# A two-layer metaformer on one core: a fifth gelu tile, another order of the small loads, and the last expert's share centred by accumulation

### Which function is being tuned?

```python
x = x + conv0(ln_c(x))          # per image: softmax attention over positions, plus a linear map
t = tokens(x)
xn = ln_t(t)                    # 8 experts, top 2 of the router, weights renormalised
y  = stack([gelu((xn * ln_g[e] + ln_b[e]) @ W1[e] + b1[e]) @ W2[e] + b2[e] for e in range(8)])
t  = t + sum over the two chosen experts of weight * y
x = x + codebook_projection(ln_c(x))
t = ln_t(tokens(x))
w = t @ wr + br                 # keep the KEEP = 127 tokens of greatest w
t = tokens(x) + where(kept, (gelu_tanh(t @ w1 + b1) @ w2 + b2) * w, 0)   # in outline
```

### What was edited?

Five `hbuf` tiles in place of four. On SyncE's queue the loads of `wr`, `ln_g` and `ln_b` stand ahead of the first half of `W1`, and that of `b1L` comes last. The centring of chunk 3 starts when 31 of the 32 expert additions are done, and two matmuls more add the centred share of the last expert from `gated`, while GpSimd adds it to `X` as well, after the first two matmuls have read `X`. VectorE waits for each half of a cast rather than for both. `res` is the same buffer as `mw`. The step lists of the four engines are written anew; shown here are the last line or lines of three of them.

```diff
-    HB = 4
+    HB = 5
...
-        wsel, mw, res = (per_chunk(n, [P, N]) for n in ("wsel", "mw", "res"))
+        wsel, mw = (per_chunk(n, [P, N]) for n in ("wsel", "mw"))
+        res = mw
...
                 sp.dma_start(dst[:], twice(w)).then_inc(attn_w_in, 16)
+            for r, v in ((R_WR, wr.rearrange("c o -> o c")), (R_G, ln_g), (R_LB, ln_b)):
+                n = v.shape[0]
+                sp.dma_start(rows[r:r + n, :].rearrange("r (g c) -> r g c", g=G), twice(v)).then_inc(rows_in, 16)
             load_w1(sp, 0)
             sp.dma_start(rows[R_B1:R_B1 + UNITS, :], ...).then_inc(rows_in, 16)
-            sp.dma_start(rows[R_B1L:R_B1L + HT, :], b1L...).then_inc(rows_in, 16)
-            for r, v in ((R_G, ln_g), (R_LB, ln_b), (R_B2, b2), (R_B2L, b2L.unsqueeze(0)), (R_WR, wr.rearrange("c o -> o c"))):
+            for r, v in ((R_B2, b2), (R_B2L, b2L.unsqueeze(0))):
                 n = v.shape[0]
                 sp.dma_start(rows[r:r + n, :].rearrange("r (g c) -> r g c", g=G), twice(v)).then_inc(rows_in, 16)
+            sp.dma_start(rows[R_B1L:R_B1L + HT, :], b1L...).then_inc(rows_in, 16)
...
 "scalar"
-                "h29 h30 b2.7 h31 b2.9 h32 b3.0 h33 b3.2 h34 b3.3 b3.7 h35 b3.9"
+                "h29 h30 b2.7 b2.9 h31 h32 b3.0 h33 b3.2 b3.3 h34 b3.7 h35 b3.9"
 "vector"
-                "b3.2 b3.3 b3.4 y0 b3.6 y1 b3.5 b3.7 b3.8 y2 y3 b3.9"
+                "b3.2 b3.3 b3.4 y0 b3.6 b3.5 y1 b3.7 b3.8 y2 y3 b3.9"
 "tensor"
-                "p28 p29 b2.6 h31 b2.5 h32 p30 b2.7 p31 b2.8 b3.0 h33 h34 b3.2 "
-                "z b3.3 p32 p33 z b3.6 p34 b3.5 h35 b3.7 p35 b3.8"
+                "p27 p28 b2.6 h31 h32 b2.5 b2.7 p29 p30 b2.8 p31 b3.0 h33 p32 "
+                "b3.2 b3.3 h34 p33 z b3.6 p34 b3.5 h35 b3.7 p35 b3.8"
...
             def add(n):
...
+                if n == STEPS - 1:
+                    pool.wait_ge(first_centred, 1)
                 gp.tensor_tensor(X[:, n // E, :], X[:, n // E, :], gated[n % 2][:], ALU.add).then_inc(added, 1)
...
             def low(j, src, parts, ready, signal):
-                dve.wait_ge(ready, (j + 1) * G)
                 for g in range(G):
+                    dve.wait_ge(ready, j * G + g + 1)
                     ve_.tensor_tensor(parts[j][half(1 - g), g, :], src[half(g), :], ...)
...
             def back(j, s):                      # vector
                 if s == 3:
+                    dve.wait_ge(added, (j + 1) * E)
                     dve.wait_ge(recon, j + 1)
...
-            def centre(l, j, bank, cols):
+            def centre(l, j, bank, cols, last=None):
                 for k in range(TT):
                     ins = te.matmul(centred_tokens(bank, cols)[:, k, :], X[:, j, k * P:(k + 1) * P], cenx[:, cols],
-                                    start=(k == 0), stop=True, skip_group_check=True)
+                                    start=(k == 0), stop=(last is None), skip_group_check=True)
+                if last is not None:
+                    ins.then_inc(first_centred, 1)
+                    pe.wait_ge(gated_ready, STEPS)
+                    for k in range(TT):
+                        ins = te.matmul(centred_tokens(bank, cols)[:, k, :], last[:, k * P:(k + 1) * P], cenx[:, cols],
+                                        start=False, stop=True, skip_group_check=True)
                 ins.then_inc(centred[l], 1)
...
             def back(j, s):                      # tensor
                 if s == 0:
-                    pe.wait_ge(added, (j + 1) * E)
+                    pe.wait_ge(added, min((j + 1) * E, STEPS - 1))
...
-                    centre(3, j, a, NORM3)
+                    centre(3, j, a, NORM3, gated[(STEPS - 1) % 2] if j == CHUNKS - 1 else None)
```

More of the change, by code:

```diff
@@ L167, in metaformer_two_layers @@
         h_ready, gelu_ready, y_ready, gated_ready, added = sems("h_ready gelu_ready y_ready gated_ready added")
-        recon, x3_ready, hiL_ready, loL_ready, wcol_ready, wrow_ready, wsel_turned, wsel_ready, beats_ready, ranked, mw_ready = sems(
-            "recon x3_ready hiL_ready loL_ready wcol_ready wrow_ready wsel_turned wsel_ready beats_ready ranked mw_ready")
+        first_centred, recon, x3_ready, hiL_ready, loL_ready, wcol_ready, wrow_ready, wsel_turned, wsel_ready, beats_ready, ranked, mw_ready = sems(
+            "first_centred recon x3_ready hiL_ready loL_ready wcol_ready wrow_ready wsel_turned wsel_ready beats_ready ranked mw_ready")
         base_ready, res_ready, out_done = sems("base_ready res_ready out_done")
@@ L213, in _ @@
                 sp.dma_start(dst[:], twice(w)).then_inc(attn_w_in, 16)
+            for r, v in ((R_WR, wr.rearrange("c o -> o c")), (R_G, ln_g), (R_LB, ln_b)):
+                n = v.shape[0]
+                sp.dma_start(rows[r:r + n, :].rearrange("r (g c) -> r g c", g=G), twice(v)).then_inc(rows_in, 16)
             load_w1(sp, 0)
             sp.dma_start(rows[R_B1:R_B1 + UNITS, :], b1.rearrange("e (t p) -> (e t) p", p=P)).then_inc(rows_in, 16)
-            sp.dma_start(rows[R_B1L:R_B1L + HT, :], b1L.rearrange("(t p) -> t p", p=P)).then_inc(rows_in, 16)
-            for r, v in ((R_G, ln_g), (R_LB, ln_b), (R_B2, b2), (R_B2L, b2L.unsqueeze(0)), (R_WR, wr.rearrange("c o -> o c"))):
+            for r, v in ((R_B2, b2), (R_B2L, b2L.unsqueeze(0))):
                 n = v.shape[0]
                 sp.dma_start(rows[r:r + n, :].rearrange("r (g c) -> r g c", g=G), twice(v)).then_inc(rows_in, 16)
+            sp.dma_start(rows[R_B1L:R_B1L + HT, :], b1L.rearrange("(t p) -> t p", p=P)).then_inc(rows_in, 16)
             sp.wait_ge(zeros_ready, 1)
```

### What did one profiled run look like?

How to read it: one execution, slowest core, us unless ns; L and a number is a source line. 1 busy time by engine, 2 the same in 40 slices (tenths; PEclk the granted TensorE clock), 3 DMA queues, 4 the chain that set the end, 5 groups by cost and what they waited for, 6 DMA issues and landing times.

```text
span 125.7 us, 2293 instructions
## 1 busy us (share of the span) xinstructions
PE 114.3 (91%) x758; PEld 78.0 (62%) x758; DVE 76.5 (61%) x216; ACT 80.3 (64%) x176; POOL 50.5 (40%) x79
## 2 busy tenths in 40 slices
PE   6974999999999999999999998999999999679970
PEld 4643757665865666766666675776757767446530
DVE  0070868987569953446973888237753369225891
ACT  0514796668999989666666491895817674953240
POOL 6660034216834342376372823417325581433000
PEclk9999999999999999999999999999999999999998
DMA  2795810000064002730001716500000000000303
GB/s 73 179 201 117 183 40 5 0 3 3 10 210 119 5 1 45 204 89 5 0 5 68 233 40 176 163 0 3 0 0 0 8 0 0 0 5 0 76 8 84
DMA packets 8239, 7.42 MB, mean 59 GB/s; under 512 B 4370, under 2 KB 6692, under 8 KB 8228
## 3 DMA queue, kind: packets, MB, share of 16 engines
q1 hardware_dynamic: 7188, 6.49, 20.0%
q10 hardware_dynamic: 1040, 0.79, 2.7%
HBM read 6.68 MB, written 0.59 MB: 58 GB/s over the span
## 4 chain that ended last, share of the span: by engine, by line
PE 69%; DVE 8%; ACT 8%; DMA 4%; SPq 4%; issue 3%; POOL 1%; DVEq 0%; ACTq 0%
PE py L926 22%; PE hid L908 12%; PE hid L909 11%; DMA rows<-in_L_ffn_wr_dram 4%; ACT ex L413 3%; PE aux L716 3%; PE aux L709 3%; PE aux L745 2%; PE aux L851 2%; PE aux L864 2%; PE aux L854 1%; SPq L219 1%; PE aux L871 1%; SPq L213 1%; DVE beats L659 1%
## 5 line engine op out<-in xcount | busy, mean ns | idle before, releaser
L460 ACT ACTIVATE hbuf<-hid,b1f 128x512 f32<-128x512 f32 x64 | 39.1, 687 | 4.4 <-PE py L926 4.0
L358 POOL TENSOR_TENSOR X<-X,gated 128x256 f32<-128x256 f32 x32 | 23.7, 742 | 24.1 <-DVE gated L698 22.5
L326 POOL TENSOR_TENSOR rs<-ve,mhalf 128x4 f32<-128x4 f32 x16 | 16.6, 1037 | 37.1 <-DVE ve L480 28.2
L926 PE MATMUL py<-hbuf,w2s 128*64 128x256 f32 x256 | 31.4, 384 | 0.0
L908 PE MATMUL hid<-xs,w1hi 128*128 128x512 f32 x64 | 27.5, 429 | 0.0
L909 PE MATMUL hid<-xs,w1lo 128*128 128x512 f32 x64 | 25.1, 392 | 0.0
L926 PEld LDWEIGHTS py<-hbuf,w2s 128*64 128x64 f32 x256 | 16.9, 136 | 10.3 <-issue 2.1
L698 DVE SCALAR_TENSOR_TENSOR gated<-py,cols,gb 128x256 f32<-128x256 f32 x32 | 15.1, 478 | 5.3 <-PE py L926 4.7
L908 PEld LDWEIGHTS hid<-xs,w1hi 128*128 128x128 f32 x64 | 12.0, 188 | 3.7 <-ACT hbuf L460 1.0
L909 PEld LDWEIGHTS hid<-xs,w1lo 128*128 128x128 f32 x64 | 12.1, 189 | 1.6
L480 DVE TENSOR_REDUCE ve<-sq 128x4 f32<-128x260 f32 x12 | 5.0, 420 | 11.1 <-ACT sq L375 11.1
(11 more groups left out here) (184 smaller groups left out, 179.7 us busy)
## 6 DMA issues: line engine op xcount, KB each, us to landing
gb<-gate_rows SPq DMA_DIRECT2D x16, 128.0 KB, 3.1
gb<-gate_rows SPq DMA_DIRECT2D x8, 256.0 KB, 4.1
w1raw<-in_L_ffn_W_dram ACTq DMA_DIRECT2D x1, 512.0 KB, 5.4
w1raw<-in_L_ffn_W_dram SPq DMA_DIRECT2D x1, 512.0 KB, 7.8
w2s<-in_L_ffn_W_dram SPq DMA_DIRECT2D x1, 512.0 KB, 4.8
out_dram<-res SPq DMA_DIRECT2D x7, 64.0 KB, 2.1
X<-in_x_dram SPq DMA_DIRECT2D x3, 128.0 KB, 3.4
X<-in_x_dram ACTq DMA_DIRECT2D x1, 128.0 KB, 3.6
```

The costliest lines, as they stand in the source:

```text
L326: gp.tensor_tensor(dst[:], src[:], mhalf[:], ALU.pow).then_inc(signal, 1)
L358: gp.tensor_tensor(X[:, n // E, :], X[:, n // E, :], gated[n % 2][:], ALU.add).then_inc(added, 1)
L460: sc.activation(hbuf[n % HB][:, t], ph(n, t)[:], ACT.Gelu, bias=b1f[:, e, t:t + 1]).then_inc(gelu_ready, 1)
L926: ins = te.matmul(py[n % 2][half(g), 0, :], w, hbuf[n % HB][:, t, g, :], start=(t == 0), stop=(t == HT - 1))
```

### What were the times without the change?

| what | value |
|---|---|
| time, median of 3 (range) | 127.22 us (126.96 to 127.48) |
| profiled execution, its own time | 127.41 us |
| its span, first to last instruction | 125.7 us |
| TensorE (PE) busy | 114.3 us, 91% of the span |
| ScalarE (ACT) busy | 80.3 us, 64% |
| VectorE (DVE) busy | 76.5 us, 61% |
| GpSimd (POOL) busy | 50.5 us, 40% |
| granted TensorE clock, mean | 0.997 |

### Faster or slower?

New time over old: 0.9938, so faster.

| what | before | after |
|---|---|---|
| time, median (range) | 127.42 us (126.96 to 127.57) | 126.48 us (126.10 to 126.87) |
| ratio, 95% interval | | 0.9938 (0.9915 to 0.996) |
| profiled execution, its own time | 127.41 us | 126.28 us |
| its span | 125.7 us | 124.6 us |
| TensorE busy | 114.3 us (91%) | 115.7 us (93%) |

By the ratio the kernel became 0.62% faster, 0.79 us of 127.42, with 0.4% to 0.85% as the interval; the two medians differ by 0.94 us. The profiled pair differs by 1.1 us of span.

The account below looks back on a forecast made before the run. TensorE was taken to bound the kernel, leaving gains mainly at the two ends: 127.2 - 0.5 - 0.7 - 0.2 = 125.8, plus 0.2 us for stalls, giving 126.0 us, range 125.0 to 127.1.

Parts of the forecast that it names:

- TensorE's full middle: From 80 to 100 us TensorE is busy throughout, so another gelu tile there buys nothing; given zero.
- The rows ahead of W1: At the front, loading three of seven rows before W1 saves 0.5 us of TensorE's 1.4 us stall.
- a third of the ceiling: At the front, the share taken of the 1.4 us ceiling, 0.5 us, as turning the rows still awaits all seven loads.
- The feared delay of W1: Strongest way to slower: W1 lands later, first hidden units slip, reordered engines stall; 128.2 us, slower given 0.08.
- The tail: At the last centring, accumulating in TensorE's bank and an earlier ScalarE table load save 0.7 us together.
- the faster centring alone gains nothing: In the tail, ScalarE's square comes behind a 1.28 us table load and two gelus, so faster centring alone gains nothing.
- fall in a gap: In the tail, the second centring that the accumulation costs was to lie mostly in a gap.
- Each half of a cast subtracted at once: On the last unit's path, subtracting each half as soon as it is cast saves 0.2 us.
- 0.2 us for stalls that the new lists bring: Inside the kernel, 0.2 us added for stalls from the new orders; TensorE's idle gaps there sum to little.
- The shared result buffer costs nothing: In the tail, sharing the result's buffer with the mask's product costs nothing; the last chunk writes it in order on one engine.

### Why was the prediction right about the time, and where its terms missed?

The main cause of the 0.79 us is the new order of the rows' loads, three of the seven ahead of W1: changed alone it gained 0.45 us (0.27 to 0.61 by its interval). With the loads put back and all the rest changed the kernel took 0.9975 of the time before, a gain of 0.32 us (0.13 to 0.5): 0.1 to 0.2 us at the casts, and what the last centring gained, most of it used up by what the new step lists cost ahead of it. Each step of the prediction in turn:

- *TensorE's full middle: another gelu tile buys nothing.* No gain was shown. With four tiles in the new kernel the time was 0.9954 (0.9937 to 0.9972) of before, against 0.9938 (0.9915 to 0.996) with five. With the old step lists, five tiles in place of four took ScalarE's waits for projections from 4.0 to 0.9 us, and the stretch from the first scores to the last gating stayed at 95.1 us. The full middle also means that a gain ahead of it is kept: with the rows' loads alone changed, that stretch took 95.12 us, before 95.11.
- *The rows ahead of W1: 0.5 us of a stall of 1.4 us.* The loads alone gave 0.45 us (0.9965 of the time before). The size was a guess, a third of the ceiling, that no row gave, so that it fits is luck in part. One pair of profiles shows 0.96 us, but the landing moves by 0.4 to 0.7 us between the profiled executions of kernels with the same order of loads. The feared delay of W1 did not come: that load was issued 1.56 us later (3.19 to 4.75 us) but took 6.0 us to land in place of 7.8, and the first hidden matmul came 1.05 us earlier (26.66 to 25.61 us). Whether it is the router's column that must not come last, or the rows' place before W1, no run separated.
- *The tail: 0.7 us by the accumulation (the last expert's share added in TensorE's bank rather than by GpSimd first) together with an earlier activation table load on ScalarE.* The size was 0.45 us (2.09 to 1.64 us from the last gating to the square), about 0.2 us of which only answers the later place of that gating, and it is the step whose mechanism missed.

  That the faster centring alone gains nothing was borne out: with the accumulation but the old step lists the stretch was 2.13 us. But the table load of 1.28 us was only one of two things that held it. With that load moved 0.8 us forward and nothing else, the stretch stayed 2.13 us; the centring was made to wait for the mask's product of chunk 2 (a chunk's back uses the two banks of the one before it), and VectorE made that product behind the last gating. With the product ahead of the gating it fell to 1.46 us, and the kernel to 0.9917 of before. By the code the product reads the other of the two banks, so the wait guards more than the data ask. The new lists move all of these, the weights' copy, the product and the accumulation; without the accumulation they gained nothing (2.09 us, 0.9995 of before).

  The prediction read ScalarE's queue, which ended at 109.50 us, and not what else holds the centring, whose matmuls ended at 109.46: of its waits the addition ended at 108.70 and the product at 108.22, so with the addition gone it could start 0.48 us sooner at most. With the old lists it started 0.38 us sooner, and the accumulation's matmuls made it 0.42 us longer (0.71 to 1.13 us). Nor did these fall in a gap, as was expected: in the kernel after, too, they end 0.45 us behind the first centring's end (108.04 to 108.49). Two waits that end together both have to go. The Trainium skill (ScalarE: Activation LUTs, What ACT_TABLE_LOAD costs) gives about 1283 ns for the load and about 1380 ns for a drain, 2.66 us together; the trace agrees on the load with 1.28 us, but gelus followed it within 0.01 us, so here the switch cost half of that.
- *Each half of a cast subtracted at once: 0.2 us.* It went with 0.1 to 0.2 us: from the square to the end every kernel with it took 16.00 to 16.08 us, the two without it 16.20 and 16.19, and the last subtraction starts 0.62 us after its first cast in place of 0.79. It was not tried alone.
- *0.2 us for stalls that the new lists bring, the idle gaps inside being little.* The stretch from the first scores to the last gating grew by 0.43 us (95.11 to 95.54) with the same 648 matmuls, and came back to 95.12 with the old lists. But the last gating now stands behind the ranking matmuls, which come ahead of the last projection, and that is about half of it. TensorE ended the 648 matmuls 95.28 to 95.35 us after the first scores in the kernels with the old lists and 95.35 to 95.49 in those with the new ones, so the stalls themselves, 0.2 us or less, were sized about right. The gaps were not so little: TensorE was idle for 1.49 us of this stretch before, and for 1.37 us after. One wait of 0.45 us can be pointed at, at 45 us, where the first hidden matmul of chunk 1 waited for the low part of its input. In the kernel after:

```profile
43.47 0.73 POOL L364 TENSOR_TENSOR X<-X,gated 128x256 f32<-128x256 f32 x1 [0.25 <-DVE gated L705]
43.52 0.74 DVE L634 TENSOR_TENSOR gate<-th,chosen 128x32 f32<-128x32 f32 x1
44.29 0.87 DVE L499 TENSOR_TENSOR xs<-xn,xs 64x256 fp32r<-64x256 f32 x2
45.26 0.47 PE L921 MATMUL hid<-xs,w1hi 128*128 128x512 f32 x1 [0.45 <-issue]
```

The subtraction (L499) ends at 45.16 us and the matmul starts at 45.26. Before, the same subtraction was done at 37.86 us, ahead of the gatings. This is not the whole account, for a wait of the old lists is gone against it. In the kernel before:

```profile
78.01 0.68 PE L709 MATMUL aux<-cenx,X 128*128 128x130 f32 x4 [0.56 <-DVE mw L664]
```

What the subtraction's new place costs was not tried by moving it, and where the remaining 0.1 to 0.2 us come from stays open.
- *The shared result buffer costs nothing.* It was not tried alone; no wait on it shows.

Sum by the runs: 0.45 us for the loads alone and 0.32 us for all the rest, 0.77 us against 0.79 measured (0.5 to 1.1 by its interval). The prediction's sum of 1.2 us was too high mostly by the tail's term. In the profiles the rest is small: from the first scores to the square it took 97.20 us before and 97.05 to 97.18 in the three kernels with both the new lists and the accumulation.

### What carries over to other kernels?

Before shortening a wait on the critical path, list every wait that ends within a few hundredths of a microsecond of it, the reuse of a buffer or bank among them: here the accumulation was worth nothing until the mask's product, on another engine and for an earlier chunk, came ahead. Where one engine was full through the middle, a gain at the front was carried whole. Cut the trace at the same events and compare the stretches, but ask whether the change moved an event among the others: here 0.2 us of gain in one stretch was 0.2 us of loss in the one ahead of it. A gain read from one pair of profiles that hangs on a DMA's landing should be held in doubt until several executions are seen: here 0.96 us shrank to 0.45.

### What did the runs show of the hardware?

A VectorE operation of 128x32 that took 0.19 us elsewhere in the kernel after took 0.74 us beside a GpSimd addition (the first two lines of the rows from 43.47 us on, above): it started 0.05 us after the addition and ended 0.06 us after its end. Another, of only 128x4, shows the same at 70.9 us of the kernel after, where alone it took 0.23 us:

```profile
70.88 0.74 POOL L364 TENSOR_TENSOR X<-X,gated 128x256 f32<-128x256 f32 x1 [0.22 <-DVE gated L705]
70.90 0.74 DVE L652 TENSOR_SCALAR wcol<-wcol,rbb 128x4 f32<-128x4 f32 x1
```

The Trainium skill (SBUF — State Buffer, SBUF: two separate sides) says that VectorE, in some forms of operation, and GpSimd share a pair of ports under an exclusive lock, and that whoever comes second waits out the whole instruction; the trace agrees for these additions, with 0.74 us in place of 0.19 and 0.23. It does not for every GpSimd instruction: by the profile's times the 0.19 us was itself measured within one, a 128x4 power of 1.02 us:

```profile
29.16 1.02 POOL L330 TENSOR_TENSOR rsg<-veg,mhalf 128x4 f32<-128x4 f32 x1
29.34 0.19 DVE L634 TENSOR_TENSOR gate<-th,chosen 128x32 f32<-128x32 f32 x1
```
